# Selective scan on one core: every fourth product of step, input and B made by GpSimd instead of VectorE

## The chip, the cores and the metric

The program runs on one core of a Trainium2 chip. The metric is the device time of one execution in microseconds (us), the median over several runs. The kernel before took 4496.29 us (three runs, 4495.48 to 4501.75). TensorE (PE) does matrix products into PSUM; VectorE (DVE), ScalarE (ACT) and GpSimd (POOL) work elementwise on tiles of 128 partitions in SBUF or PSUM. Each engine runs its own list of instructions in order, and they wait for each other by semaphores.

## The reference

The program is a chain of eight residual stages on `x` of 8 sequences of 512 tokens with 128 features: two kinds of attention, a mixture of experts, and so on. The change lies in the fifth, a selective state-space scan (Mamba), whose core is:

```python
xn = (x - mu) / jnp.sqrt(var + 1e-05) * ln_w + ln_b
x_inner, z = jnp.split(xn @ W_in.T, 2, axis=-1)
xc = <causal convolution of x_inner over 4 tokens> + conv_b
u = jax.nn.silu(xc)                                   # 256 channels
dt_low, B_ssm, C_ssm = jnp.split(u @ W_x.T, [64, 80], axis=-1)   # B and C: 16 states each
dt = jnp.clip(jax.nn.softplus(dt_low @ W_dt.T + b_dt) + 0.001, 0.001, 0.1)
A = -jnp.exp(log_A)
def step(h, inp):                                     # over 512 tokens
    dt_t, u_t, B_t, C_t = inp
    dA = jnp.exp(dt_t[:, :, None] * A)
    h = dA * h + (dt_t * u_t)[:, :, None] * B_t[:, None, :]
    y = jnp.einsum('bdn,bn->bd', h, C_t)
    return (h, y)
```

After it `y` gets `u * D`, is gated by `silu(z)`, projected back to 128 features and added to `x`.

## The kernel before, in words

`scan_stage` (L1454 to L1847) handles the 8 sequences one after the other, each as 16 "states". The 256 channels lie as two blocks of 128 partitions, so a tile of one state is 128 partitions by 1024 values in 4-byte floats. State `g` runs from 0 to 127: sequence `g // 16`, state number `n = g % 16`. For every state five things happen:

- TensorE spreads one row of B and one of C over all partitions: `psB` (L1533) and `psC` (L1535), two PSUM buffers each.
- ScalarE makes `decay` = exp(dt * A) (L1637, two instructions) and copies the spread C from PSUM to SBUF as `cs` (L1641).
- VectorE makes the drive, `drive` = dtu * psB (L1780; `dtu` is dt * u in SBUF, B is read from PSUM), and then the scan, `hid` (L1787), which reads `decay` and `drive`, both in SBUF.
- GpSimd makes `hc` = hid * cs (L1713), both in SBUF.
- TensorE adds `hc` into `psY` through an identity matrix (L1543).

Each engine's list is written by `every_turn` (L1511): turns `t` of 16 steps `n`, and in turn `t` the state work (`v`) is that of sequence t-2, while sequence t is in its `front` (normalise, project, convolve, silu, B, C and the step's matrices), sequence t-1 in `step_size` and sequence t-3 in `output`. So 8 turns do state work; in the middle ones all four kinds of work are interleaved, and which of them stands at which step is written in the code by `if n == ...`. On VectorE the order at step `n` is: the drive of the next state, `drives(g + 1)`, then `scan(g)`, then what `output`, `step_size` and `split_rest` have there: L1809 at step 1, L1795 twice at 3, L1800 and L1812 at 4, L1815 at 5, L1804 and L1819 at 6, L1822 at 7, L1828 at 11, L1831 at 13. Of these, L1795, L1804 and L1828 read one operand from PSUM; the others read SBUF alone. GpSimd's list is 16 times `hc`, with one product `dtu` (L1720) at step 9. Buffers: three of `decay`, two of `drive`, six (`AHEAD`) of `hid`, `hc` and `cs`.

Of the kernel before, what the change touches and what calls it, by code (L numbers as in the profile page):

```python
# [1445 lines left out]
DN, NS, DR, KC = 256, 16, 64, 4  # L1446
DB = DN // P
DT_MIN, DT_MAX = 0.001, 0.1
AHEAD, LATER = 6, 4
E_MAX = float(np.expm1(DT_MAX - DT_MIN))  # L1450
LOG1P = (1.0, -0.49999848, 0.33321466, -0.24672912, 0.16230307)

# [1 line left out]
def scan_stage(nc, name, x_sb, ident, w):  # L1454
# [6 lines left out]
    with ExitStack() as ctx:  # L1461
# [15 lines left out]
        bc_mid, bc_rest, bc = m.sb("bc_mid", [96, L], BF16), m.sb("bc_rest", [96, L]), m.sb("bc", [96, 3, L], BF16)  # L1477
        ex, square, low, high = (m.sb(n, [P, DB * L]) for n in ("ex", "square", "low", "high"))
        dt, dtu = m.sb("dt", [P, 2, DB, L]), m.sb("dtu", [P, 2, DB, L])
        decay, drive = m.sb("decay", [P, 3, DB, L]), m.sb("drive", [P, 2, DB, L])  # L1480
        hid, hc = (m.sb(n, [P, AHEAD, DB, L]) for n in ("hid", "hc"))
        cs, consts = m.sb("cs", [P, AHEAD, L]), m.sb("consts", [P, 3])
        y = m.sb("y", [P, DB, L])
# [20 lines left out]
            "zs_ready", "out_ps", "x_done"))  # L1504
        N_CLEARED = 3
        ALL = NB * NS

        def batch(b):
            return b if 0 <= b < NB else None
# [14 lines left out]
        @block.tensor  # L1524
        def _(pe):
            pe.wait_ge(loaded, n_loaded)

            def spread(g):
                v, n = divmod(g, NS)
                if n == 0:  # L1530
                    pe.wait_ge(bc_ready, v + 1)
                at_least(pe, drive_ready, g - 1)
                pe.matmul(psB[g % 2][:], select[:, n], bc[:, v % 3], start=True, stop=True).then_inc(b_ps, 1)  # L1533
                at_least(pe, cs_ready, g - 1)
                pe.matmul(psC[g % 2][:], select[:, NS + n], bc[:, v % 3], start=True, stop=True).then_inc(c_ps, 1)  # L1535

            def add_up(g):
                v, n = divmod(g, NS)
                pe.wait_ge(hc_ready, g + 1)
                if n == 0:  # L1540
                    at_least(pe, y_read, v)
                for d in range(DB):
                    ins = pe.matmul(psY[d][:], ident[:], hc[:, g % AHEAD, d], start=(n == 0), stop=(n == NS - 1))  # L1543
                ins.then_inc(y_added, 1)

            def front(b, n):
                if n == 1:
                    pe.wait_ge(xn2_ready, b + 1)
                    at_least(pe, zs_ready, b)
                    for q in range(TQ):  # L1550
                        ins = pe.transpose(pA[:, q * P:(q + 1) * P], xn[:, b * TQ + q], ident[:])
                    ins.then_inc(xn2T_ps, 1)
                if n == 3:
                    pe.wait_ge(xn2T_ready, b + 1)
                    pe.matmul(pA[:], w_in[:, 0], xn2T[:], start=True, stop=True)
                    pe.matmul(pB[:], w_in[:, 1], xn2T[:], start=True, stop=True).then_inc(xi_ps, 1)
                if n in (5, 7):
                    if b == 0:
                        pe.wait_ge(diag_ready, 1)
                    pe.wait_ge(xi_ready, b + 1)  # L1560
                    d, dst = ((0, pA), (1, pB))[n // 7]
                    if d == 1:
                        at_least(pe, x_done, b - 2)
                    for k in range(KC):
                        ins = pe.matmul(dst[:], conv_diag[:, d, k], xi[:, d, k:k + L], start=(k == 0), stop=(k == KC - 1))
                    ins.then_inc(conv_ps, 1)
                if n == 9:
                    pe.wait_ge(u_ready, b + 1)
                    for d in range(DB):
                        pe.matmul(pA[0:DR, :], w_dtl[:, d], u[:, b % 3, d], start=(d == 0), stop=(d == DB - 1))  # L1570
                    for d in range(DB):
                        ins = pe.matmul(pB[0:96, :], w_bc[:, d], u[:, b % 3, d], start=(d == 0), stop=(d == DB - 1))
                    ins.then_inc(low_ps, 1)
                if n == 12:
                    pe.wait_ge(dtl_ready, b + 1)
                    pe.wait_ge(rest_ready, b + 1)
                    pe.matmul(pA[:], w_dt[:, 0:P], dtl[:], start=True, stop=True)
                    pe.matmul(pB[:], w_dt[:, P:2 * P], dtl[:], start=True, stop=True).then_inc(dt_ps, 1)
                if n == 14:
                    pe.wait_ge(ex_ready, b + 1)  # L1580
                    pe.matmul(pA[:], w_in[:, 2], xn2T[:], start=True, stop=True)
                    pe.matmul(pB[:], w_in[:, 3], xn2T[:], start=True, stop=True).then_inc(z_ps, 1)

            def output(b):
                pe.wait_ge(gated, b + 1)
                if b + 3 < NB:
                    pe.wait_ge(xi_ready, b + 4)
                for q in range(TQ):
                    for d in range(DB):
                        ins = pe.matmul(pB[:, q * P:(q + 1) * P], y[:, d, q * P:(q + 1) * P], w_out[:, d],  # L1590
                                        start=(d == 0), stop=(d == DB - 1))
                ins.then_inc(out_ps, 1)

            def emit(n, fresh, sized, v, done):
                if v == 0 and n == 0:
                    spread(0)
                if v is not None and v * NS + n + 1 < ALL:
                    spread(v * NS + n + 1)
                if done is not None and n < LATER:
                    add_up(done * NS + NS - LATER + n)  # L1600
                if v is not None and n >= LATER:
                    add_up(v * NS + n - LATER)
                if fresh is not None:
                    front(fresh, n)
                if done is not None and n == 5:
                    output(done)
            every_turn(emit)

        @block.scalar
        def _(act):  # L1610
# [20 lines left out]
            def states(g):  # L1631
                v, n = divmod(g, NS)
                if n == 0:
                    act.wait_ge(dt_ready, v + 1)
                at_least(act, hid_ready, g - 2)
                for d in range(DB):
                    ins = act.activation(decay[:, g % 3, d, 1:L], dt[:, v % 2, d, 1:L], ACT.Exp, scale=a_neg[:, d, n:n + 1])  # L1637
                ins.then_inc(decay_ready, 1)
                act.wait_ge(c_ps, g + 1)
                at_least(act, hc_ready, g - AHEAD + 1)  # L1640
                act.activation(cs[:, g % AHEAD], psC[g % 2][:], ACT.Copy).then_inc(cs_ready, 1)  # L1641

            def front(b, n):
                if n == 2:
# [45 lines left out]
                    act.activation(dt[:, b % 2].rearrange("p d l -> p (d l)"), high[:], ACT.Identity, bias=consts[:, 2:3]).then_inc(dt_ready, 1)  # L1690

            def emit(n, fresh, sized, v, done):
                if v is not None:
                    states(v * NS + n)
                if sized is not None:
                    step_size(sized, n)
                if fresh is not None:
                    front(fresh, n)
# [3 lines left out]
        def _(pool):  # L1702
# [4 lines left out]
            def emit(n, fresh, sized, v, done):  # L1707
                if v is not None:
                    g = v * NS + n
                    pool.wait_ge(hid_ready, g + 1)  # L1710
                    pool.wait_ge(cs_ready, g + 1)
                    at_least(pool, y_added, g - AHEAD + 1)
                    pool.tensor_tensor(hc[:, g % AHEAD], hid[:, g % AHEAD], cs[:, g % AHEAD].unsqueeze(1).to_broadcast([P, DB, L]),  # L1713
                                       ALU.mult).then_inc(hc_ready, 1)
                if sized is not None and n == 9:
                    pool.wait_ge(dt_ready, sized + 1)
                    pool.wait_ge(u_ready, sized + 1)
                    if sized >= 2:
                        pool.wait_ge(drive_ready, (sized - 1) * NS)
                    pool.tensor_tensor(dtu[:, sized % 2], dt[:, sized % 2], u[:, sized % 3], ALU.mult).then_inc(dtu_ready, 1)  # L1720
            every_turn(emit)

# [1 line left out]
        def _(dve):  # L1724
# [48 lines left out]

            def drives(g):
                v, n = divmod(g, NS)
                dve.wait_ge(b_ps, g + 1)
                if n == 0:
                    dve.wait_ge(dtu_ready, v + 1)
                at_least(dve, hid_ready, g - 1)
                dve.tensor_tensor(drive[:, g % 2], dtu[:, v % 2], psB[g % 2][:].unsqueeze(1).to_broadcast([P, DB, L]),  # L1780
                                  ALU.mult).then_inc(drive_ready, 1)

            def scan(g):
                dve.wait_ge(decay_ready, g + 1)
                dve.wait_ge(drive_ready, g + 1)
                at_least(dve, hc_ready, g - AHEAD + 1)
                dve.tensor_tensor_scan(flat(hid[:, g % AHEAD]), flat(decay[:, g % 3]), flat(drive[:, g % 2]), 0.0,  # L1787
                                       ALU.mult, ALU.add).then_inc(hid_ready, 1)

            def output(b, n):  # L1790
# [42 lines left out]
            def emit(n, fresh, sized, v, done):  # L1833
                if v == 0 and n == 0:
                    drives(0)
                if v is not None:
                    g = v * NS + n
                    if g + 1 < ALL:
                        drives(g + 1)
                    scan(g)  # L1840
                if done is not None:
# [860 lines left out]
```

## Time and profile before

| | |
|---|---|
| median of three runs | 4496.29 us |
| the profiled execution | 4494.16 us, its span from first to last instruction 4492.4 us |
| VectorE busy over the span | 2625.1 us (58%) |
| GpSimd busy over the span | 899.0 us (20%) |
| ScalarE busy over the span | 1645.1 us (37%) |
| first scan to end of the last `hc` | 1878.8 to 2530.2 us: 651.4 us |
| in that stretch | VectorE 630.31 busy, GpSimd 407.76, ScalarE 336.17, TensorE 473.93 |

A row of a group of instructions reads: line, engine, operation, output<-inputs, shapes, count, then the busy time in us and the mean ns of one, then the engine's idle time just before them and what ended it. "Busy" is the recorded time from an instruction's start to its end. An instruction that has started and cannot go on is busy in these rows too, so the same instruction can have several durations.

### The profile page before, as it was taken

To read this page: it belongs to the slowest core of one execution; us is meant where nothing else is said; L and a number is where in the kernel's file an instruction comes from. 1 tells how busy PE (TensorE), PEld (TensorE's weight loads), DVE (VectorE), ACT (ScalarE), POOL (GpSimd) and SP (SyncE) were. 2 spreads that over 40 slices of the span, in tenths; PEclk is the share of its full clock that TensorE was granted. 3 is DMA by queue.
4 is the path that set the end of the run, shared out by engine and by line. 5 is a ranking of instruction groups with operands and counts; after the bars stand their busy time and mean duration, and the time that the engine had idled before them with its cause. 6 is when DMAs were issued, how large, how long until landed. Compare 5 with 4: busy or idle time off the path is not lost. (4 is left out here: it accounts for less than half of the span.)

```text
span 4492.4 us, 51057 instructions
## 1 busy us (share of the span) xinstructions
PE 3501.7 (78%) x16344; PEld 1661.8 (37%) x16344; DVE 2625.1 (58%) x5050; ACT 1645.1 (37%) x3231; POOL 899.0 (20%) x572
## 2 busy tenths in 40 slices
PE   2788858676769999677776659988836999799997
PEld 0222222344544443223332326655522444333433
DVE  5888545565556665599999752235114555255554
ACT  0677711001222332455554204432311555444443
POOL 2122100000000000156667362432131110000000
PEclk9999966678989999789888669999765999899999
DMA  2222000000030000000000134620212212000000
GB/s 71 45 45 45 3 6 0 19 1 3 0 93 27 0 0 6 8 0 1 0 0 0 46 103 117 162 83 11 62 49 50 41 43 45 35 8 1 0 0 19
DMA packets 132173, 140.51 MB, mean 31 GB/s; under 512 B 23915, under 2 KB 122172, under 8 KB 127240
## 3 DMA queue, kind: packets, MB, share of 16 engines
q1 hardware_dynamic: 123756, 120.88, 10.4%
q0 software_dynamic: 8192, 16.79, 1.2%
q8 instruction: 121, 1.98, 0.2%
q14 instruction: 104, 0.85, 0.1%
HBM read 87.78 MB, written 49.79 MB: 31 GB/s over the span
## 5 line engine op out<-in xcount | busy, mean ns | idle before, releaser
L556 DVE TENSOR_REDUCE l_mx<-l_psM 128x1 f32<-128x512 f32 (+3 forms) x1024 | 552.4, 585 | 271.1 <-PE l_psM L361 269.0
L686 ACT ACTIVATE l_probs<-l_psS 128x512 f32<-128x512 f32 (+3 forms) x1024 | 473.6, 515 | 332.2 <-PE l_psS L345 322.3
L858 PE MATMUL l_psO<-l_hw,l_w_down 128*128 128x512 f32 x928 | 472.7, 642 | 10.9 <-DVE l_hw L1039 10.9
L1713 POOL TENSOR_TENSOR l_hc<-l_hid,l_cs 128x1024 f32<-128x1024 f32 x128 | 379.9, 2975 | 266.6 <-DVE l_hid L1787 264.4
L1787 DVE TENSOR_TENSOR_SCAN l_hid<-l_decay,l_drive 128x1024 f32<-128x1024 f32 x128 | 389.1, 3040 | 5.1 <-ACT l_decay L1637 5.1
L384 PE MATMUL l_psO<-l_probs,l_vaug 128*32 128x256 f32 (+2 forms) x4096 | 303.0, 369 | 69.5 <-ACT l_probs L686 48.3
L1543 PE MATMUL l_psY<-l_hc,ident 128*128 128x512 f32 x512 | 284.5, 685 | 36.3 <-DVE l_y L1795 29.6
L1039 DVE TENSOR_TENSOR l_hw<-l_h,l_psW 128x512 f32<-128x512 f32 x256 | 169.8, 686 | 184.2 <-ACT l_h L918 175.3
L845 PE MATMUL l_psF<-l_xnT,l_w_up 128*128 128x512 f32 x512 | 249.6, 633 | 19.2 <-ACT l_h L918 19.2
L858 PEld LDWEIGHTS l_psO<-l_hw,l_w_down 128*128 128x128 f32 x928 | 178.3, 200 | 228.2 <-issue 191.4
L361 PE MATMUL l_psM<-l_KS,l_QS 52*128 52x512 bf16 (+3 forms) x1024 | 197.6, 379 | 80.4 <-DVE l_mx L556 55.7
L918 ACT ACTIVATE l_h<-l_psF,l_b_up 128x512 f32<-128x512 f32 x256 | 172.2, 687 | 228.0 <-PE l_psF L845 218.5
L2408 DVE SCALAR_TENSOR_TENSOR l_eq<-l_psH,l_want 128x72 bf16<-128x72 f32 x84 | 19.6, 233 | 386.0 <-PE l_psH L2077 386.0
L1637 ACT ACTIVATE l_decay<-l_dt,l_a_neg 128x511 f32<-128x511 f32 x256 | 170.0, 714 | 69.9 <-DVE l_hid L1787 69.5
L921 ACT ACTIVATE l_h<-l_psF 128x512 f32<-128x512 f32 x144 | 85.9, 597 | 292.9 <-PE l_psF L849 292.9
L1036 DVE TENSOR_TENSOR l_hh<-l_h,l_psF 128x512 f32<-128x512 f32 x144 | 99.0, 688 | 160.5 <-ACT l_h L921 157.0
L345 PE MATMUL l_psS<-l_QS,l_KS 55*128 55x512 bf16 (+3 forms) x1024 | 185.0, 356 | 7.3 <-ACT l_probs L686 6.2
L2485 POOL DMA_INDIRECT xs_scratch<-l_xn,l_slots x128 | 132.5, 1035 | 205.6 <-DVE l_slots L2392 98.0
L1780 DVE TENSOR_TENSOR l_drive<-l_dtu,l_psB 128x1024 f32<-128x1024 f32 x128 | 155.6, 1216 | 18.2 <-PE l_psB L1533 10.9
L1543 PEld LDWEIGHTS l_psY<-l_hc,ident 128*128 128x128 f32 x512 | 110.3, 219 | 144.4 <-issue 116.5
L848 PE MATMUL l_psF<-l_xnT,l_w_up 128*128 128x512 f32 x288 | 162.0, 645 | 0.1
L384 PEld LDWEIGHTS l_psO<-l_probs,l_vaug 128*32 128x32 f32 x4096 | 84.1, 110 | 187.7 <-ACT l_probs L686 100.3
(479 smaller groups left out, 5986.3 us busy)
## 6 DMA issues: line engine op xcount, KB each, us to landing
l_vtok<-xs_scratch SPq DMA_DIRECT2D x84, 192.0 KB, 2.6
os_scratch<-l_vtok SPq DMA_DIRECT2D x84, 192.0 KB
qk_scratch<-l_parts SPq DMA_DIRECT2D x32, 384.0 KB, 4.1
xs_scratch<-l_fill SPq DMA_DIRECT2D x2, 4032.0 KB, 31.3
l_QS<-qk_scratch SPq DMA_DIRECT2D x32, 192.0 KB
l_KS<-qk_scratch SPq DMA_DIRECT2D x96, 64.0 KB
l_KS<-qk_scratch SPq DMA_DIRECT2D x32, 192.0 KB
l_QS<-qk_scratch SPq DMA_DIRECT2D x32, 128.0 KB
```

What stands on the lines that cost most here:

```text
L345: pe.matmul(psS[i % 3][:, first_q[k]:L], KS[at:at + R_ALL, u % QK_BUF, h // 2, k * P:(k + 1) * P], QS[at:at + R_ALL, u % QK_BUF, h // 2, f ...
L361: pe.matmul(psM[i % 3][:, 0:width[q]], QS[at:at + R_MAX, t % QK_BUF, h // 2, q * P:(q + 1) * P], KS[at:at + R_MAX, t % QK_BUF, h // 2, 0:w ...
L384: ins = pe.matmul(psO[32 * j:32 * (j + 1), lo:hi], vaug[:, u % QK_BUF, k, g * HG + j], probs[:, k, j, lo:hi], start=(k == 0 and half == 0) ...
L556: dve.reduce_max(mx[:, t % 2, col:col + 1], psM[i % 3][:, 0:width[q]], AX.X).then_inc(sc_used, 1)
L686: act.activation(probs[:, k, j, first_q[k]:L], psS[i % 3][:, first_q[k]:L], ACT.Exp).then_inc(p_ready, 1)
L845: pe.matmul(psF[f][:], w_up[:, e, f], xnT[:, 1 - par], start=True, stop=True).then_inc(up_ps, 1)
L858: ins = pe.matmul(psO[:], w_down[:, e, f], hw[:, e % 2, f], start=(e == f == 0 and not has_bias), stop=(e == NE - 1 and f == NF - 1))
L918: act.activation(h[:, f], psF[f][:], ACT.Gelu, bias=b_up[:, e, f:f + 1]).then_inc(act_done, 1)
L1543: ins = pe.matmul(psY[d][:], ident[:], hc[:, g % AHEAD, d], start=(n == 0), stop=(n == NS - 1))
L1637: ins = act.activation(decay[:, g % 3, d, 1:L], dt[:, v % 2, d, 1:L], ACT.Exp, scale=a_neg[:, d, n:n + 1])
L1713: pool.tensor_tensor(hc[:, g % AHEAD], hid[:, g % AHEAD], cs[:, g % AHEAD].unsqueeze(1).to_broadcast([P, DB, L]), ALU.mult).then_inc(hc_re ...
L1787: dve.tensor_tensor_scan(flat(hid[:, g % AHEAD]), flat(decay[:, g % 3]), flat(drive[:, g % 2]), 0.0, ALU.mult, ALU.add).then_inc(hid_ready, 1)
```

## The change

`SHARE = 4`: of every four states, the drive of the last (`g % 4 == 3`, `by_pool(g)`) is made by GpSimd. GpSimd reads its B from `bs`, a new SBUF tile, which ScalarE copies out of `psB` (`pool_spread`). TensorE spreads the B of such a state four states ahead, so the order in which B rows are spread becomes 0, 3, 1, 2, 4, 7, 5, 6, 8, 11, ... (`spreads_of_b`), still over two PSUM buffers. `drive` gets four buffers instead of two; `AHEAD` is 5 instead of 6. VectorE drops the drives that it gives away, and the scan of such a state waits for GpSimd's (`pool_drives`). In GpSimd's list the drive of state g+3 stands right behind `hc(g)`, for g = 0, 4, 8, 12.

```diff
-AHEAD, LATER = 6, 4
+AHEAD, LATER = 5, 4
+SHARE = 4
...
-        decay, drive = m.sb("decay", [P, 3, DB, L]), m.sb("drive", [P, 2, DB, L])
+        decay, drive = m.sb("decay", [P, 3, DB, L]), m.sb("drive", [P, SHARE, DB, L])
+        bs = m.sb("bs", [P, L])
...
+            return g % SHARE == SHARE - 1
...
+            return g + 1 - (g + 1) // SHARE
...
+        spreads_of_b = [0, SHARE - 1]
+        for g in range(ALL):
+            spreads_of_b += [p for p in (g + 1,) if p < ALL and not by_pool(p)]
+            spreads_of_b += [p for p in (g + SHARE,) if p < ALL and by_pool(p)]
+        b_order = {g: i for i, g in enumerate(spreads_of_b)}
...
+                if i >= 2:
+                    read = spreads_of_b[i - 2]
+                    pe.wait_ge(*((bs_ready, read // SHARE + 1) if by_pool(read) else (drive_ready, dve_drives(read))))
+                pe.matmul(psB[i % 2][:], select[:, n], bc[:, v % 3], start=True, stop=True).then_inc(b_ps, 1)
...
                 act.activation(cs[:, g % AHEAD], psC[g % 2][:], ACT.Copy).then_inc(cs_ready, 1)
+                if by_pool(g) and g + SHARE < ALL:
+                    pool_spread(g + SHARE)
+
+            def pool_spread(g):
+                act.wait_ge(b_ps, b_order[g] + 1)
+                at_least(act, pool_drives, g // SHARE)
+                act.activation(bs[:], psB[b_order[g] % 2][:], ACT.Copy).then_inc(bs_ready, 1)
...
+                    if by_pool(g + SHARE - 1):
+                        p = g + SHARE - 1
+                        pool.wait_ge(bs_ready, p // SHARE + 1)
+                        pool.wait_ge(dtu_ready, v + 1)
+                        pool.tensor_tensor(drive[:, p % SHARE], dtu[:, v % 2], bs[:].unsqueeze(1).to_broadcast([P, DB, L]),
+                                           ALU.mult).then_inc(pool_drives, 1)
...
             def scan(g):
                 dve.wait_ge(decay_ready, g + 1)
-                dve.wait_ge(drive_ready, g + 1)
+                dve.wait_ge(*((pool_drives, g // SHARE + 1) if by_pool(g) else (drive_ready, dve_drives(g))))
                 at_least(dve, hc_ready, g - AHEAD + 1)
...
-                    if g + 1 < ALL:
+                    if g + 1 < ALL and not by_pool(g + 1):
                         drives(g + 1)
                     scan(g)
```

VectorE, steps 5 to 7 of a middle turn. Before (L1780 is a drive, here of states 6, 7 and 8; L1787 a scan; the rest is work of the neighbouring sequences):

```order
L1780 TENSOR_TENSOR l_drive<-l_dtu,l_psB 128x1024
L1787 SCALAR_TENSOR_TENSOR l_hid<-l_decay,l_drive 128x1024
L1815 TENSOR_TENSOR l_high<-l_high,l_square 128x1024
L1780 TENSOR_TENSOR l_drive<-l_dtu,l_psB 128x1024
L1787 SCALAR_TENSOR_TENSOR l_hid<-l_decay,l_drive 128x1024
L1804 TENSOR_TENSOR x_sb<-x_sb,l_pB 128x512
L1819 TENSOR_TENSOR l_high<-l_high,l_low 128x1024
L1780 TENSOR_TENSOR l_drive<-l_dtu,l_psB 128x1024
L1787 SCALAR_TENSOR_TENSOR l_hid<-l_decay,l_drive 128x1024
L1822 TENSOR_TENSOR l_high<-l_high,l_ex 128x1024
```

The same steps after the change (L1825 is the drive, L1832 the scan):

```order
L1825 TENSOR_TENSOR l_drive<-l_dtu,l_psB 128x1024
L1832 SCALAR_TENSOR_TENSOR l_hid<-l_decay,l_drive 128x1024
L1860 TENSOR_TENSOR l_high<-l_high,l_square 128x1024
L1832 SCALAR_TENSOR_TENSOR l_hid<-l_decay,l_drive 128x1024
L1849 TENSOR_TENSOR x_sb<-x_sb,l_pB 128x512
L1864 TENSOR_TENSOR l_high<-l_high,l_low 128x1024
L1825 TENSOR_TENSOR l_drive<-l_dtu,l_psB 128x1024
L1832 SCALAR_TENSOR_TENSOR l_hid<-l_decay,l_drive 128x1024
L1867 TENSOR_TENSOR l_high<-l_high,l_ex 128x1024
```

The drive of state 7 has left VectorE's list; nothing else moved there.

GpSimd, one middle turn. Before:

```order
L1720 TENSOR_TENSOR l_dtu<-l_dt,l_u 128x1024
L1713 TENSOR_TENSOR l_hc<-l_hid,l_cs 128x1024 x16
L1720 TENSOR_TENSOR l_dtu<-l_dt,l_u 128x1024
```

After (L1765 is `dtu`, L1752 is `hc`, L1758 the new drive):

```order
L1765 TENSOR_TENSOR l_dtu<-l_dt,l_u 128x1024
L1752 TENSOR_TENSOR l_hc<-l_hid,l_cs 128x1024 x3
L1758 TENSOR_TENSOR l_drive<-l_dtu,l_bs 128x1024
L1752 TENSOR_TENSOR l_hc<-l_hid,l_cs 128x1024 x4
L1758 TENSOR_TENSOR l_drive<-l_dtu,l_bs 128x1024
L1752 TENSOR_TENSOR l_hc<-l_hid,l_cs 128x1024 x4
L1758 TENSOR_TENSOR l_drive<-l_dtu,l_bs 128x1024
L1752 TENSOR_TENSOR l_hc<-l_hid,l_cs 128x1024 x4
L1758 TENSOR_TENSOR l_drive<-l_dtu,l_bs 128x1024
L1752 TENSOR_TENSOR l_hc<-l_hid,l_cs 128x1024
L1765 TENSOR_TENSOR l_dtu<-l_dt,l_u 128x1024
```

Four drives a turn came in, each of the shape of an `hc`.

## Rows read from the trace of the kernel before

**Rows 1.** The page, part 1: busy us and share of the span by engine.
```profile
PE 3501.7 (78%) x16344; PEld 1661.8 (37%) x16344; DVE 2625.1 (58%) x5050; ACT 1645.1 (37%) x3231; POOL 899.0 (20%) x572
```

**Rows 2.** Busy time by stretch: eight turns of state work (stretch, length, engines, clock, DMA).
```profile
1878.80:1958.40 79.60, 60.88 (x133) 24.28 (x133) 75.90 (x39) 49.29 (x79) 43.80 (x17) 0.79 0.00 0
...
2207.90:2291.00 83.10, 62.01 (x152) 25.22 (x152) 81.17 (x45) 46.17 (x74) 51.82 (x18) 0.88 0.00 0
...
2374.10:2454.20 80.10, 49.38 (x112) 18.45 (x112) 79.03 (x42) 32.73 (x53) 53.24 (x17) 0.81 0.00 0
2454.20:2530.20 76.00, 51.26 (x109) 19.82 (x110) 70.40 (x35) 24.41 (x41) 51.48 (x18) 0.78 0.00 0
sum 651.40, PE 473.93 PEld 190.84 DVE 630.31 ACT 336.17 POOL 407.76; mean PE 59.24 PEld 23.86 DVE 78.79 ACT 42.02 POOL 50.97
```

**Rows 3.** Timeline 2206 to 2217 us, a middle turn: start, duration, engine, line.
```profile
2206.70 2.36 POOL L1713 TENSOR_TENSOR l_hc<-l_hid,l_cs 128x1024 f32<-128x1024 f32 x1 [2.23 <-DVE l_hid L1787]
2206.72 1.22 DVE L1780 TENSOR_TENSOR l_drive<-l_dtu,l_psB 128x1024 f32<-128x1024 f32 x1
2207.86 3.34 DVE L1787 TENSOR_TENSOR_SCAN l_hid<-l_decay,l_drive 128x1024 f32<-128x1024 f32 x1
...
2211.28 2.35 POOL L1713 TENSOR_TENSOR l_hc<-l_hid,l_cs 128x1024 f32<-128x1024 f32 x1 [2.23 <-DVE l_hid L1787]
```

**Rows 4.** Timeline 2225 to 2241 us, the same turn.
```profile
2228.20 2.28 DVE L1787 TENSOR_TENSOR_SCAN l_hid<-l_decay,l_drive 128x1024 f32<-128x1024 f32 x1
2230.40 1.19 DVE L1800 TENSOR_TENSOR l_y<-l_y,l_zs 128x1024 f32<-128x1024 f32 x1
2230.56 3.25 POOL L1713 TENSOR_TENSOR l_hc<-l_hid,l_cs 128x1024 f32<-128x1024 f32 x1 [2.26 <-DVE l_hid L1787]
2231.51 3.38 DVE L1812 SCALAR_TENSOR_TENSOR l_high<-l_square,l_high 128x1024 f32<-128x1024 f32 x1
2234.81 1.21 DVE L1780 TENSOR_TENSOR l_drive<-l_dtu,l_psB 128x1024 f32<-128x1024 f32 x1
2235.94 2.28 DVE L1787 TENSOR_TENSOR_SCAN l_hid<-l_decay,l_drive 128x1024 f32<-128x1024 f32 x1
```

**Rows 5.** Timeline 2262 to 2270 us, the same turn.
```profile
2262.11 3.10 DVE L1787 TENSOR_TENSOR_SCAN l_hid<-l_decay,l_drive 128x1024 f32<-128x1024 f32 x1
...
2263.02 4.34 POOL L1720 TENSOR_TENSOR l_dtu<-l_dt,l_u 128x1024 f32<-128x1024 f32 x1
2265.31 1.22 DVE L1780 TENSOR_TENSOR l_drive<-l_dtu,l_psB 128x1024 f32<-128x1024 f32 x1
2266.45 3.06 DVE L1787 TENSOR_TENSOR_SCAN l_hid<-l_decay,l_drive 128x1024 f32<-128x1024 f32 x1
2267.32 4.33 POOL L1713 TENSOR_TENSOR l_hc<-l_hid,l_cs 128x1024 f32<-128x1024 f32 x1
```

**Rows 6.** Timelines of GpSimd from 2469 us and VectorE from 2471 us, last turn.
```profile
2468.02 6.65 POOL L1713 TENSOR_TENSOR l_hc<-l_hid,l_cs 128x1024 f32<-128x1024 f32 x2
...
2472.56 4.26 DVE L1787 TENSOR_TENSOR_SCAN l_hid<-l_decay,l_drive 128x1024 f32<-128x1024 f32 x1
```

**Rows 7.** Groups by line and shape, 1878.8 to 2530.2 us.
```profile
L1787 DVE TENSOR_TENSOR_SCAN l_hid<-l_decay,l_drive 128x1024 f32<-128x1024 f32 x128 | 389.1, 3040 | 5.1 <-ACT l_decay L1637 5.1
L1713 POOL TENSOR_TENSOR l_hc<-l_hid,l_cs 128x1024 f32<-128x1024 f32 x128 | 379.9, 2975 | 266.6 <-DVE l_hid L1787 264.4 <-ACT l_cs L1641 2.2
...
L1780 DVE TENSOR_TENSOR l_drive<-l_dtu,l_psB 128x1024 f32<-128x1024 f32 x126 | 153.2, 1216 | 12.3 <-PE l_psB L1533 5.0 <-DVE l_hid L1787 0.5
...
L1641 ACT ACTIVATE l_cs<-l_psC 128x512 f32<-128x512 f32 x128 | 74.5, 582 | 60.0 <-PE l_psC L1535 60.0
...
L1720 POOL TENSOR_TENSOR l_dtu<-l_dt,l_u 128x1024 f32<-128x1024 f32 x7 | 28.4, 4060 | 0.0
```

**Rows 8.** Timeline 2518 to 2531 us, the end of the state work.
```profile
2520.23 5.51 DVE L1787 TENSOR_TENSOR_SCAN l_hid<-l_decay,l_drive 128x1024 f32<-128x1024 f32 x2
...
2523.64 6.54 POOL L1713 TENSOR_TENSOR l_hc<-l_hid,l_cs 128x1024 f32<-128x1024 f32 x2 [2.23 <-DVE l_hid L1787]
```

More of the change, by code:

```diff
@@ L1506, in scan_stage, with by_pool, dve_drives @@
         ALL = NB * NS
+        bs_ready, pool_drives = m.sem("bs_ready"), m.sem("pool_drives")
+        def by_pool(g):
+            return g % SHARE == SHARE - 1
+        def dve_drives(g):
+            return g + 1 - (g + 1) // SHARE
[4 more added lines that the diff above has]
+        b_order = {g: i for i, g in enumerate(spreads_of_b)}
         def batch(b):
@@ L1526, in _, with spread_b, spread_c @@
             pe.wait_ge(loaded, n_loaded)
-            def spread(g):
+            def spread_b(g):
                 v, n = divmod(g, NS)
[L1530 to L1533, printed above, removed]
+                pe.wait_ge(bc_ready, v + 1)
+                i = b_order[g]
+                if i >= 2:
+                    read = spreads_of_b[i - 2]
+                    pe.wait_ge(*((bs_ready, read // SHARE + 1) if by_pool(read) else (drive_ready, dve_drives(read))))
+                pe.matmul(psB[i % 2][:], select[:, n], bc[:, v % 3], start=True, stop=True).then_inc(b_ps, 1)
+            def spread_c(g):
+                v, n = divmod(g, NS)
                 at_least(pe, cs_ready, g - 1)
@@ L1595, in emit @@
                 if v == 0 and n == 0:
-                    spread(0)
-                if v is not None and v * NS + n + 1 < ALL:
-                    spread(v * NS + n + 1)
+                    spread_b(0)
+                    spread_c(0)
+                    spread_b(SHARE - 1)
+                if v is not None:
+                    g = v * NS + n
+                    if g + 1 < ALL:
+                        if not by_pool(g + 1):
+                            spread_b(g + 1)
+                        spread_c(g + 1)
+                    if by_pool(g) and g + SHARE < ALL:
+                        spread_b(g + SHARE)
                 if done is not None and n < LATER:
@@ L1641, in states @@
                 act.activation(cs[:, g % AHEAD], psC[g % 2][:], ACT.Copy).then_inc(cs_ready, 1)
+                if by_pool(g) and g + SHARE < ALL:
+                    pool_spread(g + SHARE)
[3 more added lines that the diff above has]
+                act.activation(bs[:], psB[b_order[g] % 2][:], ACT.Copy).then_inc(bs_ready, 1)
             def front(b, n):
@@ L1692, in emit @@
             def emit(n, fresh, sized, v, done):
+                if v == 0 and n == 0:
+                    pool_spread(SHARE - 1)
                 if v is not None:
@@ L1718, in emit @@
                     if sized >= 2:
-                        pool.wait_ge(drive_ready, (sized - 1) * NS)
+                        pool.wait_ge(drive_ready, dve_drives((sized - 1) * NS - 1))
                     pool.tensor_tensor(dtu[:, sized % 2], dt[:, sized % 2], u[:, sized % 3], ALU.mult).then_inc(dtu_ready, 1)
@@ L1775, in drives @@
                 v, n = divmod(g, NS)
-                dve.wait_ge(b_ps, g + 1)
+                dve.wait_ge(b_ps, b_order[g] + 1)
                 if n == 0:
                     dve.wait_ge(dtu_ready, v + 1)
-                at_least(dve, hid_ready, g - 1)
-                dve.tensor_tensor(drive[:, g % 2], dtu[:, v % 2], psB[g % 2][:].unsqueeze(1).to_broadcast([P, DB, L]),
+                at_least(dve, hid_ready, g - SHARE + 1)
+                dve.tensor_tensor(drive[:, g % SHARE], dtu[:, v % 2], psB[b_order[g] % 2][:].unsqueeze(1).to_broadcast([P, DB, L]),
                                   ALU.mult).then_inc(drive_ready, 1)
@@ L1784, in scan @@
                 dve.wait_ge(decay_ready, g + 1)
-                dve.wait_ge(drive_ready, g + 1)
+                dve.wait_ge(*((pool_drives, g // SHARE + 1) if by_pool(g) else (drive_ready, dve_drives(g))))
                 at_least(dve, hc_ready, g - AHEAD + 1)
-                dve.tensor_tensor_scan(flat(hid[:, g % AHEAD]), flat(decay[:, g % 3]), flat(drive[:, g % 2]), 0.0,
+                dve.tensor_tensor_scan(flat(hid[:, g % AHEAD]), flat(decay[:, g % 3]), flat(drive[:, g % SHARE]), 0.0,
                                        ALU.mult, ALU.add).then_inc(hid_ready, 1)
```

## The prediction, made before the result was known

> **What bounds the kernel now.** I first look at which engine the page calls busy, then at the busy time by turn, then at single instructions in order of time, because only there can one see what a long duration is made of. Over the span TensorE leads and GpSimd has 20% [rows 1]; that average says nothing about the stage that changes. In the 651.4 us of state work VectorE is busy 630.31 us, 97%, and GpSimd 407.76, 63% [rows 2]. Read so, VectorE is full, GpSimd has a third of its time free, and a VectorE instruction moved to GpSimd looks like a gain.
>
> The timeline says otherwise. A scan lasts 2.28 us at 2228.20 [rows 4] but 3.34 at 2207.86 [rows 3], same shape. The long one begins while `hc` runs on GpSimd (2206.70 to 2209.06) and ends at 2211.20, 2.14 after `hc` has ended: it stood still for the rest of `hc` and then did its work. It also goes the other way: `hc` started at 2230.56 while L1800 (2230.40 to 2231.59) was running, took 3.25 instead of 2.36 and ended at 2233.81, 2.22 after L1800; L1812, started at 2231.51, ended at 2234.89, 1.08 after `hc` [rows 4]. And where both engines have work queued they alternate: `dtu` from 2263.02 ends at 2267.36, 2.15 after the scan that ended at 2265.21; the next scan ends at 2269.51, 2.15 after `dtu`; `hc` at 2271.65, 2.14 after that scan [rows 5]. So a VectorE instruction that reads two SBUF tiles and a GpSimd product never proceed together; one of them holds something the other needs. I call it the passage. The drive is different: it reads B from PSUM, starts 0.02 us after an `hc` and takes its usual 1.22 [rows 3] (mean 1216 ns of 126, [rows 7]). It doesn't need the passage, and it runs inside the time in which `hc` holds it.
>
> So the stage is bound by the passage. Prices with work queued: scan 2.15, GpSimd product 2.15, a VectorE operation of 128x1024 on SBUF 1.12 (1.19 recorded for L1800, less the 0.08 by which neighbours overlap) or 1.08 (L1812), L1831 at half the length about 0.55, an estimate. A middle turn: 16 scans 34.4, 17 products 36.55, six operations 6.6, L1831 0.55: 78.1 of its 83.1 us [rows 2]. The other 5.0 is slack of the passage: in a plain state `hc` starts 0.08 after the scan and shows 2.35, together 0.28 more than 2.15 (the cycle is 4.58, [rows 3], against 4.30 in [rows 5]), and in a few places a drive isn't covered, as at 2234.81, where GpSimd has nothing because no new `hid` is there [rows 4]. Over the eight turns: 128 scans 275.2, 135 products 290.3, VectorE's others 46.4 + 3.3 = 49.7, sum 615.2; slack 36.2.
>
> **Removed and added.** VectorE loses 32 drives of 1.22 us, 39 us of its queue. I value them at close to nothing: in a plain state the cover is the `hc` of 2.35 that holds the passage anyway. GpSimd gains 32 products. The trace has no GpSimd drive, but it has two neighbours of the same size and engine, both from SBUF to SBUF: `hc`, with the same broadcast second input, and `dtu`, without. Both hold the passage for 2.15 with work queued before them [rows 5]; the highest price is 2.43, a fresh start with its 0.08 (2.35 in rows 3); the lowest would be nothing, if all were done while the passage is empty, and that is excluded beyond the slack of 36.2 us. I take 2.15, the case with queued work, since a GpSimd with 21 products a turn nearly always has some: 32 x 2.15 = 68.8 us.
>
> The slack that is given back. I write down who comes next at the passage in a middle turn, by three rules seen in the rows: the one that asked first goes first; GpSimd's next product asks as soon as its last ends and its inputs are there; VectorE asks after its drive, if it has one (Sn scan, hn `hc`, dn GpSimd's drive, Ln a VectorE line): h13 S15 h14 S0 h15 S1 h0 L1809 d3 S2 h1 S3 h2 h3 S4 L1800 h4 L1812 d7 S5 L1815 h5 S6 h6 L1819 (empty) S7 L1822 h7 S8 h8 S9 d11 S10 h9 S11 dtu S12 h10 S13 h11 L1831 h12 S14 d15, and again. GpSimd is behind by one or two products for most of the turn, so the passage is handed over without a gap. What stays: two places where GpSimd follows itself (d15 h13; h2 h3, where L1795 twice and a drive, 2.6 us, outlast h2), each 0.16 over 2.15 (two in 6.65, less 4.34 for the first, 2.31, [rows 6]): 0.3. Two fresh starts (h6, h8): 0.56. Three products right behind a short VectorE operation (h4, h5, h7), 2.22 instead of 2.15: 0.2. One drive uncovered, that of state 8, behind L1819: 1.13, and 0.13 because the scan then shows 2.28: 1.26. Sum 2.3 against 5.0 before: 2.7 given back. A middle turn becomes 83.1 + 8.6 - 2.7 = 89.0, +5.9.
>
> Five such turns 29.5. The first (79.6, no output work, so fewer uncovered drives to win) I put at +6.5, the seventh (80.1) at +6, the last (76.0, mostly plain states, up to eight fresh starts of 0.28 and one uncovered drive to give back) at +5. Sum +47. At the end of the stretch nothing changes: already now two scans run back to back and two `hc` follow them, 4.4 us after the last scan [rows 8].
>
> **The other edits.** ScalarE gets 32 copies of 582 ns (as L1641, [rows 7]), 18.6 us beside 336 busy of 651; a scan waits for `decay` only 5.1 us in all [rows 7], and the passage walk delays scans by more than a copy. Nothing; up to 32 x 0.58 = 18.6 if that cover is gone. A late `bs` would block GpSimd's list, with the `hc` behind it: but `bs` for d7 is copied behind the `cs` of state 3, whose decay asks only that S0 is done, some four states before it is needed. Four `drive` buffers and a B spread earlier only loosen waits; TensorE's list blocks for the drive of one or two states back, as before. `AHEAD` 5 for 6: a scan now waits for the `hc` five states back, and the walk has GpSimd behind by two at most. All at zero, 0 to +10 together. The scan that waits for GpSimd's drive (`pool_drives`) is the new wait: behind it in VectorE's list stand the next scans and operations, and through them everything. In the walk it waits at S15 alone: d15 ends, h13 goes in at once, S15 follows; counted above.
>
> A page of the Trainium skill speaks against this change: SBUF — State Buffer, Who interferes with whom, says that a VectorE instruction with two SBUF inputs contends with a GpSimd one that reads SBUF, that whoever issues first holds the shared pair throughout, and that one with a single SBUF input doesn't contend. Rows 3 to 5 agree. By it the sum is the one above; by another page of the skill, Perfetto Trace Analysis, Optimizing Scalar/DVE Operations, where a saturated VectorE may be relieved through GpSimd (with a warning on the shared read port), it would be that of the second rival below.
>
> **The sum.** Profiled execution 4494.2 + 47 = 4541; it lies 2.1 below the median of the runs, so the forecast for the median is 4496.3 + 47 = 4543.5, say 4544 (+1.05%).
>
> **Rivals.**
> 1. Slack isn't given back: GpSimd's drive comes so late that VectorE stands at every fourth scan, and the wake-up gaps there eat what the queue saves. For it: the new wait lies on the bounding engine 32 times. Against: the walk. +68.8, to +78 if every product costs 2.43: 4565 to 4574. Chance 0.17.
> 2. VectorE's queue is the bound, and the passage is shared, not held. It would show between one VectorE scan and the next, in all 32 groups of four; its price is 32 x 1.22 = 39 us less: 4457. For it: 97% busy, 5.1 us of scans waiting for `decay`. Against: rows 3 to 5, where each meeting adds up to the hundredth. It decides if GpSimd's drive costs the passage less than the 1.22 that VectorE saves. Chance 0.03.
> 3. The passage loses nearly all slack: +68.8 - 36.2 = +32.6, 4529. For it: GpSimd never short of work. Against: the uncovered drive of state 8 stays. Chance 0.17 for anything near it.
> 4. The change doesn't bite (the passage is free in other places, drive and `hc` overlap on GpSimd): within 0.2%, 4496. Nothing speaks for it but that the stage is 14.5% of the span. Chance 0.03.
>
> The forecast has 0.60. Range 4520 to 4570: below, rival 3 and a little for the two-sided error of the prices; above, rival 1. A change under 0.2% (9 us) couldn't be told from none here. Slower has 0.60 + 0.17 + 0.17 = 0.94; faster 0.03; same 0.03.
>
> **What would show it.** In the new profile: the stretch of state work near 698 us instead of 651; GpSimd's drives with durations near 4.3 (waiting included), not 2.4 throughout; scans mostly 3 us or more, also where no drive stands before them; middle turns near 89 us; GpSimd waiting for `hid` far under the 264.4 us of now; VectorE with a new idle of a few us for GpSimd's drive, and passage times that still add. I am wrong if a scan of 2.3 us lies wholly inside a GpSimd product, if middle turns are under 85 us, or if ScalarE or TensorE ends the idle time before scans or GpSimd's drives.

## The result, and the profile after

The changed kernel takes 4541.64 us (median of 4 runs, 4536.2 to 4544.44) against 4495.89 for the kernel before (4 runs, 4473.62 to 4501.75): the ratio over all of them is 1.011, interval 1.0074 to 1.0145. Forecast were 4544 and 4520 to 4570. The whole interval lies above 1, so the kernel is slower, though only by 1.1%.

The profiled execution has a span of 4534.4 us. The page, part 1 (busy us and share of the span, as [rows 1]):

```profile
PE 3499.2 (77%) x16344; PEld 1659.6 (37%) x16344; DVE 2668.6 (59%) x5018; ACT 1659.8 (37%) x3263; POOL 1092.8 (24%) x604
```

VectorE has 32 instructions fewer and is busy 43 us longer; GpSimd has 32 more and 194 us more, six for each. Neither fits the price of an instruction, since both contain waiting. Busy time by stretch, the first, a middle, the seventh and the last turn, which answer to [rows 2]:

```profile
1887.10:1971.50 84.40, 57.02 (x124) 21.98 (x124) 82.05 (x36) 47.93 (x78) 68.69 (x20) 0.82 0.00 0
2238.80:2327.80 89.00, 64.56 (x152) 26.57 (x152) 86.70 (x39) 47.89 (x78) 75.59 (x22) 0.86 0.00 0
2416.90:2505.30 88.40, 53.18 (x118) 21.62 (x118) 84.94 (x37) 38.03 (x63) 74.99 (x22) 0.75 0.00 0
2505.30:2587.80 82.50, 47.52 (x107) 18.90 (x108) 73.63 (x31) 25.97 (x44) 80.27 (x22) 0.81 0.00 0
```

From the first scan to the last `hc` it is 700.7 us now, 651.4 before: +49.3. Groups by line over that stretch, which answer to [rows 7]:

```profile
L1832 DVE TENSOR_TENSOR_SCAN l_hid<-l_decay,l_drive 128x1024 f32<-128x1024 f32 x128 | 455.6, 3567 | 22.6 <-issue 14.6 <-ACT l_decay L1667 7.8
L1752 POOL TENSOR_TENSOR l_hc<-l_hid,l_cs 128x1024 f32<-128x1024 f32 x128 | 450.1, 3533 | 121.9 <-DVE l_hid L1832 121.9
...
L1758 POOL TENSOR_TENSOR l_drive<-l_dtu,l_bs 128x1024 f32<-128x1024 f32 x32 | 124.7, 3895 | 0.0
```

The scan became 0.5 us longer on average without anything in it having changed, GpSimd's new drive takes 3.9 us and never waits for an input, and GpSimd's idle time before `hc` fell from 264.4 to 121.9 us. The order at the passage (what the prediction calls the thing that a VectorE instruction with two SBUF inputs and a GpSimd product can't hold together) can be read in the timeline. This is the end of a middle turn, VectorE's and GpSimd's rows only:

```profile
2315.61 4.32 DVE L1832 TENSOR_TENSOR_SCAN l_hid<-l_decay,l_drive 128x1024 f32<-128x1024 f32 x1
...
2317.75 4.33 POOL L1758 TENSOR_TENSOR l_drive<-l_dtu,l_bs 128x1024 f32<-128x1024 f32 x1
2319.86 1.19 DVE L1825 TENSOR_TENSOR l_drive<-l_dtu,l_psB 128x1024 f32<-128x1024 f32 x1
2322.04 10.95 POOL L1752 TENSOR_TENSOR l_hc<-l_hid,l_cs 128x1024 f32<-128x1024 f32 x3
2322.16 4.36 DVE L1832 TENSOR_TENSOR_SCAN l_hid<-l_decay,l_drive 128x1024 f32<-128x1024 f32 x1 [1.12 <-issue]
```

This is "S14 d15 h13 S15" of the prediction: S14 ends at 2319.93, d15 2.15 later at 2322.08; `hc` follows at once, and S15, which VectorE could start only when d15 had signalled (1.12 us idle), stands behind it and ends at 2326.52.

The one place where the passage stands empty, behind L1864 (L1819 of the kernel before), is in the same turn:

```profile
2279.28 3.00 DVE L1864 TENSOR_TENSOR l_high<-l_high,l_low 128x1024 f32<-128x1024 f32 x1
2282.20 1.21 DVE L1825 TENSOR_TENSOR l_drive<-l_dtu,l_psB 128x1024 f32<-128x1024 f32 x1
2283.34 2.28 DVE L1832 TENSOR_TENSOR_SCAN l_hid<-l_decay,l_drive 128x1024 f32<-128x1024 f32 x1
```

Nothing holds the passage beside this drive, and the scan behind it takes its undisturbed 2.28.

### The profile page after: what moved, and what is told of

The parts are those of the page before. It is cut to its first block and busy times, and to the rows that moved or that the text cites. A ratio compares the mean times of both kernels' runs of the same rounds, so it can differ in the third digit from the quotient of the medians.

```text
span 4534.4 us, 51241 instructions
## 1 busy us (share of the span) xinstructions
PE 3499.2 (77%) x16344; PEld 1659.6 (37%) x16344; DVE 2668.6 (59%) x5018; ACT 1659.8 (37%) x3263; POOL 1092.8 (24%) x604
## 5 line engine op out<-in xcount | busy, mean ns | idle before, releaser
L1752 POOL TENSOR_TENSOR l_hc<-l_hid,l_cs 128x1024 f32<-128x1024 f32 x128 | 450.1, 3533 | 121.9 <-DVE l_hid L1832 121.9
L1832 DVE TENSOR_TENSOR_SCAN l_hid<-l_decay,l_drive 128x1024 f32<-128x1024 f32 x128 | 455.6, 3567 | 22.6 <-issue 14.6
L1565 PE MATMUL l_psY<-l_hc,ident 128*128 128x512 f32 x512 | 296.3, 709 | 46.2 <-DVE l_y L1840 24.9
L845 PE MATMUL l_psF<-l_xnT,l_w_up 128*128 128x512 f32 x512 | 249.8, 633 | 19.4 <-ACT l_h L918 19.4
L848 PE MATMUL l_psF<-l_xnT,l_w_up 128*128 128x512 f32 x288 | 162.0, 645 | 0.0
L849 PE MATMUL l_psF<-l_xnT,l_w_up 128*128 128x512 f32 x288 | 152.0, 610 | 0.0
```

What stands on the lines that cost most here:

```text
L845: pe.matmul(psF[f][:], w_up[:, e, f], xnT[:, 1 - par], start=True, stop=True).then_inc(up_ps, 1)
```

## The experiments

All stretches run from the start of the first scan to the end of the last `hc` in the profiled execution; turns are from first scan to first scan. I compare these, not whole programs, where a few us decide: in the single profiles the stages that nothing touches move by more (the first attention stage 577.5 to 589.5 us, the tree stage 781.5 to 799.2). Every kernel below has one profiled execution, and e1, e2, e3, e5, e7, e8 and e10 ran once in all. How far a stretch can be trusted shows in the five middle turns of the kernel before, 83.12 to 83.15 us. In e3 and e10 every fourth drive is left out of the computation, so they only price it and are no kernels to use.

| kernel | stretch, us | middle turn, us |
|---|---|---|
| before | 651.4 | 83.1 |
| changed | 700.7 | 89.1 |
| e1 rest of the change alone | 651.3 | 83.1 |
| e2 fourth drive on VectorE, B from SBUF | 685.1 | 87.4 |
| e3 as changed, fourth drive left out | 639.0 | 81.6 |
| e4 drive in PSUM | 588.0 | 76.3 to 77.3 |
| e5 SHARE = 2 | 807.9 | 102.9 |
| e6 e4 with fourth drive on GpSimd | 650.5 | 84.3 to 85.6 |
| e7 as changed, drive two states ahead | 709.9 | 90.1 |
| e8 as changed, drive one state ahead | 735.4 | 93.8 |
| e9 e6 with B through the C bank | 615.0 | 80.9 to 81.9 |
| e10 e4 with fourth drive left out | 578.2 | 74.9 to 77.1 |

**e1**, the other edits alone (and `drive` with four buffers):

```diff
-AHEAD, LATER = 6, 4
+AHEAD, LATER = 5, 4
...
+                if g % SHARE == SHARE - 1:
+                    act.activation(bs[:], psC[g % 2][:], ACT.Copy).then_inc(bs_ready, 1)
```

> The kernel before with the rest of the change alone: AHEAD 5, four drive buffers, and for every fourth state one more ScalarE copy of 128x512 out of PSUM (of the spread C row, before cs). All drives stay with VectorE. My theory (the stage is bound by what VectorE's two-SBUF-input operations and GpSimd's products hold in turn, the 'passage'): none of this touches it, so middle turns stay at 83.1 us (within 0.3) and the stretch from first scan to last hc at 651 us (within 2). Rival (a part of the +49 us of the changed kernel comes from the shorter AHEAD or from ScalarE): 655 to 670 us.

651.3 us, turns 83.1: neither the shorter `AHEAD` nor the 32 copies cost anything. What e1 doesn't have is the new order of the B rows; e3 below has it, with `AHEAD` 5 and the copies, and takes 639.0, so that isn't the cost either. The 49 us come from the moved drives.

**e2**, the same drives on VectorE, from SBUF:

```diff
+                if by_pool(g):
+                    dve.wait_ge(bs_ready, g // SHARE + 1)
+                    dve.tensor_tensor(drive[:, g % SHARE], dtu[:, v % 2], bs[:].unsqueeze(1).to_broadcast([P, DB, L]),
+                                      ALU.mult).then_inc(pool_drives, 1)
```

> The changed kernel, but every fourth drive is made by VectorE again, from the SBUF copy bs instead of PSUM; GpSimd makes only hc and dtu. Passage theory: such a drive now needs the passage, 1.12 us each, and slips in between the scan and hc, so about 0.9 to 1.1 us more for each of 32: the stretch becomes 680 to 687 us (before 651.4), middle turns 86.5 to 87.5 us. Rival (moving the drive to GpSimd costs time only because GpSimd is slow; where VectorE reads B from doesn't matter): 651 us, middle turns 83.1.

685.1 us: +33.7, 1.05 us per drive, with no product added to GpSimd. Timeline of VectorE and GpSimd (L1819 is the drive from `bs`, L1826 one from PSUM):

```profile
2100.00 1.19 DVE L1826 TENSOR_TENSOR l_drive<-l_dtu,l_psB 128x1024 f32<-128x1024 f32 x1
2100.16 2.36 POOL L1752 TENSOR_TENSOR l_hc<-l_hid,l_cs 128x1024 f32<-128x1024 f32 x1 [2.23 <-DVE l_hid L1833]
...
2104.59 1.19 DVE L1819 TENSOR_TENSOR l_drive<-l_dtu,l_bs 128x1024 f32<-128x1024 f32 x1
2104.75 3.25 POOL L1752 TENSOR_TENSOR l_hc<-l_hid,l_cs 128x1024 f32<-128x1024 f32 x1 [2.23 <-DVE l_hid L1833]
```

Both drives take 1.19; beside the one from PSUM `hc` takes 2.36, behind the one from SBUF 3.25. The engine is the same and so is its speed; where the second operand lies decides.

**e3**, every fourth drive cut to one element per partition:

```diff
-                        pool.tensor_tensor(drive[:, p % SHARE], dtu[:, v % 2], bs[:].unsqueeze(1).to_broadcast([P, DB, L]),
+                        pool.tensor_tensor(drive[:, p % SHARE, 0, 0:1], dtu[:, v % 2, 0, 0:1], bs[:, 0:1],
```

> The changed kernel with GpSimd's drive cut to one element per partition; so every fourth drive is left out of the computation altogether (the scans of those states read a constant tile), while all waits stay. It prices what VectorE's queue was relieved of. Passage theory: the removed VectorE drives ran inside hc's hold; only some slack of the passage comes back, 1 to 2.5 us a turn: middle turns 80.5 to 82.2 us, the stretch 631 to 644 us. Rival (VectorE's queue is the bound): 32 x 1.22 = 39 us less, 612 us, middle turns 78.2.

639.0 us: taking 39 us of drives out of VectorE's queue, with next to nothing in return, brings 12.4. So even if GpSimd made them almost for free, it would earn a third of what VectorE's rows promise. Against the changed kernel it is 61.7 us, 1.93 for each full product over the small one that stays.

**e4**, the scan out of the passage: the drive is written to PSUM, so that the scan reads only one operand from SBUF. The drive also stands right before its own scan now, and B and C have one PSUM buffer each instead of two.

```diff
-        psB = [m.ps(f"psB{i}", [P, L]) for i in range(2)]
-        psC = [m.ps(f"psC{i}", [P, L]) for i in range(2)]
+        psB = [m.ps("psB0", [P, L])]
+        psC = [m.ps("psC0", [P, L])]
+        drive = m.ps("drive", [P, DB, L])
```

> The kernel before with the drive tile in PSUM (two banks, one buffer, made right before its scan), psB and psC with one bank each instead of two. The scan now reads one operand from SBUF and one from PSUM. Passage theory: scan and hc no longer exclude each other; scans last 2.2 to 2.4 us everywhere, VectorE's own queue becomes the bound: 16 x (1.22 + 2.28 + about 0.1 of waiting) + about 10 of the rest = 68 us a middle turn, TensorE (62 busy of 83 now) close behind; the stretch 540 to 590 us, the program 4385 to 4435 us. Rival (the two engines hinder each other whatever the scan reads, or a scan from PSUM is as slow): scans still over 3 us, the stretch 640 us or more.

4419.17 us (4 runs) against 4487.56 for the kernel before in the seven runs made beside them, ratio 0.9854, interval 0.9827 to 0.9882: faster than both kernels. Timeline of VectorE and GpSimd (L1788 the scan, L1781 the drive):

```profile
2105.44 2.35 POOL L1714 TENSOR_TENSOR l_hc<-l_hid,l_cs 128x1024 f32<-128x1024 f32 x1 [1.75 <-DVE l_hid L1788]
2105.47 1.23 DVE L1781 TENSOR_TENSOR l_drive<-l_dtu,l_psB 128x1024 f32<-128x1024 f32 x1
2106.78 2.29 DVE L1788 TENSOR_TENSOR_SCAN l_hid<-l_decay,l_drive 128x1024 f32<-128x1024 f32 x1
```

The scan starts 1.0 us before `hc` ends and still takes 2.29; compare [rows 3], 3.34. All 128 scans over the stretch:

```profile
L1788 DVE TENSOR_TENSOR_SCAN l_hid<-l_decay,l_drive 128x1024 f32<-128x1024 f32 x128 | 292.7, 2286 | 32.2 <-ACT l_decay L1638 21.3 <-issue 1.3
```

My turn of 68 us was too low (76.3 to 77.3). VectorE is busy for 67.9 us of it, as I had it, but it now idles as well, for decays (21.3 us over the stretch) and other inputs, which I had left out.

**e5**, twice as many drives moved:

```diff
-SHARE = 4
+SHARE = 2
```

> The changed kernel with SHARE = 2: every second drive (64 of 128) on GpSimd, two drive buffers. Passage theory: twice the products are added, 64 x 2.15 = 137.6 us, but the slack that can be given back is no larger than for the first 32 (36.2 us in all, about 20 of it already used); GpSimd now follows itself more often (0.16 each). The stretch becomes 651.4 + 137.6 - 20 to 30 = 758 to 770 us, middle turns 97 to 99 us. Rival (VectorE's queue counts, GpSimd has a third of its time free): 573 us. Rival (the cost lies in the hand-over of each GpSimd drive to its scan, +49 / 32 = 1.5 us each): 651.4 + 98 = 749 us.

807.9 us, 38 to 50 above what I expected, 2.45 for each product. No stated case fits. The scans now wait for GpSimd's drive:

```profile
L1832 DVE TENSOR_TENSOR_SCAN l_hid<-l_decay,l_drive 128x1024 f32<-128x1024 f32 x128 | 356.5, 2796 | 267.0 <-POOL l_drive L1758 207.5 <-issue 36.4 <-ACT l_decay L1667 22.9
```

**e7 and e8** ask whether lead time is the cause, that is, how many states GpSimd's drive is made ahead of the scan that reads it. With `SHARE = 2` GpSimd's drive stands right before its own scan, in the changed kernel three states ahead.

```diff
-                    if by_pool(g + SHARE - 1):
-                        p = g + SHARE - 1
+                    if by_pool(g + 2):
+                        p = g + 2
```

(e7; in e8 `g + 1` in both places.)

> The changed kernel, with GpSimd's drive one place later in its list: the drive of state g+2 stands behind hc(g), instead of that of g+3. Same work, same passage time. What is in question is why SHARE = 2 cost 156 us instead of the 107 to 119 expected: there the drive stands right before its scan (g+1 behind hc(g)). If lead time is what counts, some slack comes back here: middle turns 90 to 92 us (changed kernel 89.1), the stretch 706 to 720 us (changed kernel 700.8). If lead time doesn't matter (the number of products alone does): 700.8 within 2.

> The same with the drive of state g+1 behind hc(g), as it stands in the SHARE = 2 kernel, but for every fourth state only. Each scan that waits for it starts from an empty passage: no slack is given back and each of 32 costs another 0.16 (GpSimd behind itself) + 0.09 + 0.13 (scan starting by semaphore): the stretch 651.4 + 68.8 + 12 = 732 us, middle turns 93 us. This is the first rival of the prediction made on purpose; and 64 such drives would be 651.4 + 137.6 + 24 = 813, near the 807.9 measured with SHARE = 2. If lead time doesn't matter: 700.8 within 2.

709.9 and 735.4 us, with the same instructions: e7 within its 706 to 720, e8 at 3.4 more than its 732. Lead time counts. In e8 the timeline shows the loss (first GpSimd's rows, then VectorE's):

```profile
2298.57 2.35 POOL L1752 TENSOR_TENSOR l_hc<-l_hid,l_cs 128x1024 f32<-128x1024 f32 x1 [2.23 <-DVE l_hid L1832]
2300.88 3.34 POOL L1758 TENSOR_TENSOR l_drive<-l_dtu,l_bs 128x1024 f32<-128x1024 f32 x1
...
2301.92 1.21 DVE L1825 TENSOR_TENSOR l_drive<-l_dtu,l_psB 128x1024 f32<-128x1024 f32 x1
2304.30 2.29 DVE L1832 TENSOR_TENSOR_SCAN l_hid<-l_decay,l_drive 128x1024 f32<-128x1024 f32 x1 [1.18 <-issue]
```

GpSimd's drive ends at 2304.22, the scan starts at 2304.30 with 2.29, GpSimd has nothing left to do and the passage changes hands with a gap. The excess of e8 over before is 84.0 us for 32, 2.6 each, near the 2.45 of e5.

**e6, e9, e10**: does the change pay once the scans are out of the passage? e6 is e4 with every fourth drive on GpSimd; e9 sends its B row through the bank of C instead of the only `psB`; e10 leaves those drives out, with GpSimd's product, `bs` and its B row gone.

```diff
-        drive = m.ps("drive", [P, DB, L])
+        psD = m.ps("psD", [P, DB, L])
...
-                    drives(v * NS + n)
+                    if not by_pool(g):
+                        drives(g)
...
+                dve.tensor_tensor_scan(flat(hid[:, g % AHEAD]), flat(decay[:, g % 3]), flat((drive if by_pool(g) else psD)[:]), 0.0,
```

The B row of GpSimd's drives in e9:

```diff
+            def spread_p(g):
+                at_least(pe, cs_ready, g - 1)
+                pe.matmul(psC[0][:], select[:, n], bc[:, v % 3], start=True, stop=True).then_inc(p_ps, 1)
```

> The kernel with the drive in PSUM, and on top of it the change: every fourth drive by GpSimd, from bs, into SBUF (its B is spread three states ahead, one bank of psB). Three of four scans read PSUM and are free of GpSimd. If VectorE's queue bounds that kernel (stretch 588.0 us, middle turns 76.8), taking 32 drives of 1.23 us plus 0.08 of waiting from it gives up to 42 us less; but every fourth scan reads two SBUF tiles again and can wait up to 2.15 us behind a GpSimd product, of which there are 21 instead of 17 a turn. I expect 565 to 595 us, most likely 578: a small gain, where the same move cost 49 us before. Rival (a GpSimd product is never worth it on this chip): 620 us or more.

> The drive in PSUM and every fourth drive by GpSimd, as in the run before, but B for GpSimd's drive goes through the bank of the C rows, which ScalarE reads anyway, so that VectorE's one B bank is no longer held by a row spread ahead. If the 650.5 us of that run (against 588.0 without GpSimd's drives) came from that bank, the stretch falls to 570 to 600 us, and the turns to 73 to 78; whether it is below 588.0 says if the move pays once the scans are out of the passage. If it came from the scans that read SBUF again, or from GpSimd's longer list: over 630 us.

> The kernel with the drive in PSUM, with every fourth drive (and its B row) left out of the computation: neither VectorE nor GpSimd makes it, and those scans read a constant SBUF tile. It is the ceiling of what relieving VectorE of these 32 drives can bring there (42 us by its own rows, from 588.0 to 546). If VectorE's queue bounds that kernel, the stretch is 546 to 560 us, and the two attempts at 650.5 and 615.0 failed by their feeding; if the ring of waits VectorE, TensorE, ScalarE bounds it: 570 to 590 us, and no way of moving the drive could have brought much.

e6: 650.5 us (program 4493.44 in ten runs, 4494.31 for the kernel before beside them, ratio 1.0001, interval 0.9979 to 1.0024); e9: 615.0 us (4441.6 in four runs against 4486.09, ratio 0.9904, interval 0.9872 to 0.9935). Both miss what I expected, and both are slower than e4: the change doesn't pay there either. The two groups of scans in e9, one reading PSUM, one GpSimd's drive in SBUF:

```profile
L1835 DVE TENSOR_TENSOR_SCAN l_hid<-l_decay,l_psD 128x1024 f32<-128x1024 f32 x96 | 219.4, 2286 | 21.3 <-ACT l_decay L1672 13.9
L1835 DVE TENSOR_TENSOR_SCAN l_hid<-l_decay,l_drive 128x1024 f32<-128x1024 f32 x32 | 90.6, 2832 | 42.0 <-ACT l_decay L1672 42.0
```

In one kernel, on one engine, the scan that reads PSUM takes 2286 ns on average over 96, the other 2832: the cleanest sign of the passage. The shortest of those 32 take 2.27 us, so SBUF itself isn't slower. 32 times 0.55 is 17 us. The idle time before scans grew too, to 63 us from e4's 32, mostly for `decay`. Together 48 us, more than the 39 of drives saved. The shared bank made 35 us of e6's excess over e4.

e10 takes 578.2 us, 9.8 less than e4 and not 42 less. But it isn't the clean ceiling that I expected it to be. Its 32 scans without a drive read a tile in SBUF, and they wait for GpSimd as those of e9 do:

```profile
L1825 DVE TENSOR_TENSOR_SCAN l_hid<-l_decay,l_psD 128x1024 f32<-128x1024 f32 x96 | 219.5, 2287 | 29.1 <-ACT l_decay L1668 21.8
L1825 DVE TENSOR_TENSOR_SCAN l_hid<-l_decay,l_drive 128x1024 f32<-128x1024 f32 x32 | 90.7, 2836 | 20.9 <-ACT l_decay L1668 20.9
```

That is 32 times 0.55, 17.6 us, which have nothing to do with how full VectorE is. Without them e10 would take 561 us at the least, an estimate, which is at the edge of what I expected if VectorE's queue is the bound (546 to 560). So e10 doesn't decide between that queue and the ring of waits between VectorE, TensorE and ScalarE. What it does show: e9 takes 36.8 us more than e10, 1.15 for each product with its B row, while the waiting of the 32 scans is in both. And the idle time before scans is 50 us in e10 already, which has no B row to copy, so of the 31 us by which it grew from e4 to e9 at most 13 come with that row (ScalarE waits 47.9 us for it in e9). Why the decays come late, which wait is the longest, and whether the change would gain with more PSUM banks, stays open.

## Why the prediction was right, and where it was off

- **What bounds the stage** (the passage, not VectorE's 97%): shown by e2 (same engine, other memory, +33.7), e4 (GpSimd's work unchanged, scan at 2.29) and the two groups of e9. Rival 2, 4457 us, falls with e3: even with the product almost gone the stretch gains 12.4 us and not 39.
- **The price of a product, 2.15**: queued ones keep it (2322.08 less 2319.93 above; the scan that follows `hc`, too).
- **The order at the passage**: the prediction's list of who comes next stands in the trace instruction by instruction, with the one uncovered drive (2282.20, behind L1864) and the two places where GpSimd follows itself; middle turns 89.1, predicted 89.0. GpSimd's drives weren't all near 4.3 us, though: those of states 3 and 7 stand behind a short operation of VectorE and take 3.33, which makes the mean 3.9.
- **The first, seventh and last turn** were estimated, not walked: +6.5, +6 and +5 against +4.8, +8.2 and +6.6 measured. Each is off by up to 2.2, and the errors partly cancel: their sum is 17.5 against 19.6. The whole stretch is +49.3 against +47.
- **The new wait**: named at S15 alone. In the first six turns it is there, 1.12 us each. In the seventh it is 3.42, and in the last it comes at S3, S11 and S15 with 4.46 together: over half of the 14.6 us of idle ("issue") lies in the two turns that were estimated and came out too low.
- **ScalarE and AHEAD at zero**: e1 confirms it. In the changed kernel ScalarE's copy into `bs` also waits for GpSimd's last drive, 102.4 us in all, which e1 doesn't have and the prediction doesn't name; it costs little, as scans wait 7.8 us for `decay` against 5.1 before. Taken by the letter, these 7.8 us are a sign that I had named for being wrong ("if ScalarE ... ends the idle time before scans"); it was drawn too tight, since the kernel before shows it too. I had also said that `bs` is never late: GpSimd's drive has 0.0 us of idle.
- **Rival 1** (slack not given back, 720 us and more of stretch) didn't happen here, but is real: e8, with 735.4, makes it by moving one instruction two places in GpSimd's list. I had weighed it without saying on what it depends; it is the lead of the product over its scan. For e5 I then applied the walk's result to a list with another lead, and missed by 38.
- **Outside the stretch** I had nothing. The span grew by 42.0, the stretch by 49.3: in the scan stage 3 us more stand before and after it, and the stages around it are 10 us shorter in this profile. They vary so between kernels in which they are the same (the note above the table), and the four runs of the kernel before lie 28 us apart. So the agreement of 4541.64 with 4544 to 2 us is partly luck; that of the middle turns isn't. (4496.3 + 47 is 4543.3, not 4543.5; it changes nothing.)

## What to carry to other kernels

A full engine whose instructions have two durations may be waiting inside them: find which neighbour's instruction ends just before they get going, and add up both engines' work as one queue before moving anything from one to the other. Look where the operands lie: an operation that reads PSUM ran beside GpSimd here, and what made the kernel faster was moving an operand to PSUM (1.5%), while moving an operation to GpSimd made it slower (1.1%). If a product must go to the helper, let it stand some states ahead of its reader; right before it, it cost 2.6 us instead of 1.5.

## What the runs showed of the hardware that I had not expected

A scan reading one operand from SBUF and one from PSUM takes 2.29 us, the same as from SBUF twice when undisturbed (2.28), and GpSimd's product beside it keeps its 2.35. A GpSimd product of one element per partition is shown with 1.17 us in e3 where it stands behind an operation of VectorE:

```profile
2139.93 3.29 DVE L1857 SCALAR_TENSOR_TENSOR l_ex<-l_ex 128x1024 f32<-128x1024 f32 x1
2142.10 1.17 POOL L1760 TENSOR_TENSOR l_drive<-l_dtu,l_bs 128x1 f32<-128x1 f32 x1
```

Most of it is waiting for L1857, which ends at 2143.22; the product ends 0.05 later. The shortest of the 32 takes 0.18 us (the three numbers behind the colon are the shortest, the median and the longest, in ns):

```profile
L1760 POOL TENSOR_TENSOR l_drive<-l_dtu,l_bs x32: 183/2167/2181, 1898.2 to 2521.5; 128x1 f32<-128x1 f32 x32
```

The other 31 take 1.17 to 2.18. So even the smallest product stands in the queue.
